# An attention kernel on one core: four buffers of exponentials, and the values' products of two key chunks issued together

## The chip, the cores and the metric

The kernel runs on one core of a Trainium2 chip. The metric is the device time of one execution in microseconds (us), median over several runs; less is better.

## The reference

The reference is one layer of a vision transformer on 4 images of 56 x 56 = 3136 tokens with hidden size 192: tokens from patches, then attention on the normalised tokens, then a quantised feed-forward part. What the change touches is the attention, with 12 heads of 16 channels:

```python
scores = jnp.einsum('bhid,bhjd->bhij', q, k) / jnp.sqrt(jnp.asarray(HEAD_DIM, hidden_states.dtype))
scores = scores + _chebyshev_bias(alphas, s, hidden_states.dtype)[None]
probs = jax.nn.softmax(scores, axis=-1)
ctx = jnp.einsum('bhij,bhjd->bhid', probs, v)
```

## The kernel before

Three phases follow each other: a token phase (to about 800 us of the span, and the row maxima of the first head group in it), the attention phase (about 800 to 6056 us), and the feed-forward phase. Only `attention_phase` is touched.

The 12 heads go in 3 groups of 4, so with 4 images there are 12 (image, group) bodies. In each body a loop runs over 7 tiles of 448 query tokens (`iteration`, L718 to L747): 84 iterations. Inside an iteration the 3136 keys go by in 25 chunks of 128, numbered k = 0 to 24. For one chunk TensorE issues three kinds of products, in an order that is written out by hand in `iteration`:

- scores (`scores`, L679): for each of the 4 heads, keys by queries, into `st_ps` [128 keys, 448 queries], bf16, two heads (a pair) per semaphore count. There are only two slots of `st_ps`, one for each pair, so the scores of pair p in chunk k wait until ScalarE has taken the exponential of pair p in chunk k - 1 (`p_done`).
- score tiles for the maxima (`score_max`, L668): the same kind of product once more, but for the **next** group's (or image's) shift, queries by keys, into `s_ps`. `s_ps` has SB = 3 banks, which tiles take in turn, so tile i waits until VectorE has read tile i - 3 (`s_read`). VectorE reduces each tile to its row maxima (`tiles`, L806, reduce at L815). There are 4 such tiles for a chunk, 100 for an iteration, in 76 of the 84 iterations. The last tile of the next-to-last body, and all 7 of the last body, have none.
- the values' products (`values`, L689): for the 4 heads of a chunk, V of 17 columns (16 channels and a column of ones that gives the sum) by the exponentials `P`, fp32, added up over all chunks in `o_ps`. Head h writes partitions 32h to 32h + 16, so the four heads sit in four column strips of the array. One fp32 product appears in the profile as two matmuls, eight for the four heads of a chunk.

ScalarE (L777 to L792) takes for each chunk two exponentials, each of one pair of heads (128 x 896), from `st_ps` into `P`, and at an iteration's end copies `o_ps` out. `P` has 2 chunk buffers.

Within a chunk the order on TensorE is: scores of pair 0; two score tiles; scores of pair 1; one score tile; the values' products of chunk k - 1 (`if k:`, L736); one score tile. After the last chunk come the values' products of chunk 24. TensorE works in the order of its instructions, so where one waits, all behind it wait.

Of the kernel before, what the change touches and what calls it, by code (L numbers as in the profile page):

```python
# [8 lines left out]
FP32 = mybir.dt.float32  # L9
BF16 = mybir.dt.bfloat16  # L10
ALU = mybir.AluOpType
ACT = mybir.ActivationFunctionType
# [13 lines left out]
TILE = 448  # L26
# [6 lines left out]
CHUNKS = -(-TOKENS // CHUNK)  # L33
# [4 lines left out]
VW = HEAD_DIM + 1  # L38
# [28 lines left out]
def hold(eng, passed, sem, value):  # L67

    eng.wait_ge(sem, value)
    eng.sem_inc(passed, 1)  # L70
# [18 lines left out]
def token_phase(nc, pat, wt, pe, wqk, wv, bias_r, alphas, key_rows, h_d, qk_d, v_d, g_d, kb_d, A0, B0, tile_max, row_max):  # L89
# [4 lines left out]
    assert UNITS - HALF_UNITS == 2 * TILES and HALF_UNITS % 2 == 0  # L94
    PER = CHUNKS * GROUP
    SLOTS = 20
    K1 = HIDDEN - 128
    with ExitStack() as ctx:
# [77 lines left out]
        def slot_tiles(p, slot):  # L176

            share = PER // 2
            return range(p * share + share * slot // SLOTS, p * share + share * (slot + 1) // SLOTS)
# [88 lines left out]
        def _(pe_):  # L268
# [45 lines left out]
            def body(u, p, more, it=None):  # L314
                def slot(j):

                    for i in slot_tiles(p, j) if it is not None else ():
                        k, h = divmod(i, GROUP)
                        pe_.wait_ge(s_read, it * PER + (i + 1))
                        nc.tensor.matmul(s_ps[:, i % 2, 0:TILE], A0[0:MAX_ROWS, h, k * CHUNK:(k + 1) * CHUNK],  # L320
# [230 lines left out]
def attention_phase(nc, ident_d, qk_d, v_d, g_d, kb_d, ctx_d, A0, B0, tile_max, row_max):  # L551
# [3 lines left out]

    PAIRS = GROUP // 2
    SB = 3
    PER = CHUNKS * GROUP
    with ExitStack() as ctx:
        def sb(name, shape, dt):  # L560
            return ctx.enter_context(nc.sbuf_tensor(name, shape, dt))

        def sem(name):
            return ctx.enter_context(nc.semaphore(name))
# [1 line left out]
        A = [A0] + [sb(f"A{g}", [128, GROUP, PADDED], BF16) for g in range(1, GROUPS)]  # L566
        B = [B0] + [sb(f"B{g}", [128, GROUP, PADDED], BF16) for g in range(1, GROUPS)]
        V = [sb(f"V{g}", [128, CHUNKS, GROUP, VW], FP32) for g in range(GROUPS)]
        P = sb("P", [128, 2, PAIRS, 2, TILE], FP32)
        ctx_sb = sb("ctx_sb", [128, TILE], FP32)  # L570
        neg = sb("neg", [128, GROUP, CHUNKS], FP32)
        shift = sb("shift", [128, 2, GROUP * CHUNKS], BF16)
# [4 lines left out]
        st_ps = ctx.enter_context(nc.psum_tensor("st_ps", [128, PAIRS, 2, 512], FP32))  # L577
        s_ps = ctx.enter_context(nc.psum_tensor("s_ps", [128, SB, 512], FP32))
        o_ps = ctx.enter_context(nc.psum_tensor("o_ps", [128, 512], FP32))
# [11 lines left out]
        st_full, p_done, pv_done, o_copied, ctx_out = (sem("a_" + n) for n in ("st_full", "p_done", "pv_done", "o_copied", "ctx_out"))  # L591
# [74 lines left out]
        @block.tensor  # L666
        def _(pe):
            def score_max(g, base, it, i):  # L668

                k, h = divmod(i, GROUP)  # L670

                if i == 0:
                    pe.wait_ge(s_read, base + 1)
                elif i >= SB:
                    pe.wait_ge(s_read, base + (i - SB + 2))
                nc.tensor.matmul(s_ps[:, i % SB, 0:TILE], A[g][0:MAX_ROWS, h, k * CHUNK:(k + 1) * CHUNK],  # L676
                                 B[g][0:MAX_ROWS, h, bass.ds(it * TILE, TILE)], start=True, stop=True).then_inc(s_full, 1)

            def scores(g, base, it, k, pair):  # L679

                j = PAIRS * k + pair
                if k >= 1:
                    pe.wait_ge(p_done, base + (j - PAIRS + 1))
                for e in range(2):
                    h = 2 * pair + e
                    mm = nc.tensor.matmul(st_ps[:, pair, e, 0:TILE], B[g][:, h, k * CHUNK:(k + 1) * CHUNK],  # L686
                                          A[g][:, h, bass.ds(it * TILE, TILE)], start=True, stop=True)
                mm.then_inc(st_full, 1)

            def values(g, n_it, k):  # L690

                if k == 0:
                    pe.wait_ge(o_copied, n_it + 1)
                pe.wait_ge(p_done, n_it * (PAIRS * CHUNKS) + (PAIRS * k + PAIRS))
                for h in range(GROUP):
                    mm = nc.tensor.matmul(o_ps[32 * h:32 * h + VW, 0:TILE], V[g][:, k, h, :], P[:, k % 2, h // 2, h % 2, :],  # L696
                                          start=(k == 0), stop=(k == CHUNKS - 1))
                mm.then_inc(pv_done, 1)

            def turn(n):  # L700

                pe.wait_ge(lo_done, n + 1)
                for s in range(2):
                    mm = nc.tensor.transpose(turn_ps[:, s * CHUNK:(s + 1) * CHUNK], shift[:, s, :], ident[:])
                mm.then_inc(turned, 1)

            def first():
                pe.sem_inc(pv_done, 1)
                pe.wait_ge(ident_cast, 1)
                pe.wait_ge(cleared, 1 + GROUPS + 2 * (GROUPS - 1))  # L710
                turn(0)
                pe.wait_ge(qk_in[1], 16 * 2 * len(PARTS_A))
                pe.wait_ge(bias_in[1], BIAS_LOADS)
                pe.wait_ge(bias_in[2], BIAS_LOADS)
                pe.wait_ge(rows_done, 1)
                for i in range(PER):
                    score_max(1, 0, 0, i)

            def iteration(g, n_it, it, mg, m_it, late=0):


                base = n_it * (PAIRS * CHUNKS)
                s_base = (n_it + 1) * PER

                def score_tiles(k, part):

                    if mg is not None and k >= late:
                        for i in ((0, 1), (2,), (3,))[part]:
                            score_max(mg, s_base, m_it, GROUP * (k - late) + i)

                for k in range(CHUNKS):
                    scores(g, base, it, k, 0)
                    score_tiles(k, 0)
                    scores(g, base, it, k, 1)
                    score_tiles(k, 1)
                    if k:  # L736
                        values(g, n_it, k - 1)
                    score_tiles(k, 2)
                    if late and k == 0:
                        turn_next()  # L740
                if mg is not None:
                    for i in range(PER - GROUP * late, PER):
                        score_max(mg, s_base, m_it, i)
                values(g, n_it, CHUNKS - 1)

            turn_next = None

            def body(b, g, n, left):
                nonlocal turn_next
                ng, nng = (g + 1) % GROUPS, (g + 2) % GROUPS  # L750
                pe.wait_ge(shift_in, n * 32 + 32)
                hold(pe, passed, v_in[g], b * 32 + 32)
                with pe.Fori(0, TILES - 1) as it:
                    iteration(g, n * TILES + it, it, ng if left else None, it + 1)

                def turn_next():
                    turn(n + 1)
                    if left == 2:

                        pe.wait_ge(qk_in[nng], (after(b, g) + (0 if nng == 0 else 1)) * (32 * len(PARTS_A)))  # L760
                        pe.wait_ge(rows_done, n + 2)

                iteration(g, n * TILES + (TILES - 1), TILES - 1, nng if left == 2 else None, 0, late=1 if left else 0)

            groups(pe, first, body)

        @block.scalar
        def _(act):  # L770
            act.wait_ge(ident_in, 16)
            nc.scalar.copy(ident[:], ident_f[:]).then_inc(ident_cast, 1)
            act.sem_inc(o_copied, 1)

            nc.scalar.activation(exp_one[:], ident_f[:, 0:1], ACT.Exp)

            def body(b, g, n, left):  # L777
                with act.Fori(0, TILES) as it:
                    n_it = n * TILES + it
                    base = n_it * (PAIRS * CHUNKS)  # L780
                    for k in range(CHUNKS):

                        if k >= 2:
                            act.wait_ge(pv_done, n_it * CHUNKS + k)
                        elif k == 0:
                            act.wait_ge(pv_done, n_it * CHUNKS + 1)
                        for pair in range(PAIRS):
                            act.wait_ge(st_full, base + (PAIRS * k + pair + 1))
                            nc.scalar.activation(P[:, k % 2, pair, :, :], st_ps[:, pair, :, 0:TILE], ACT.Exp).then_inc(p_done, 1)  # L789
                    act.wait_ge(pv_done, n_it * CHUNKS + (CHUNKS + 1))  # L790
                    act.wait_ge(ctx_out, n_it * 16 + 16)
                    nc.scalar.copy(ctx_sb[:], o_ps[:, 0:TILE]).then_inc(o_copied, 1)  # L792

            groups(act, lambda: None, body)

        @block.vector
        def _(dve):
# [10 lines left out]
            def tiles(m, fresh):  # L808
# [3 lines left out]
                for i in range(PER):  # L812
                    k, h = divmod(i, GROUP)
                    dve.wait_ge(s_full, m * PER + (i + 1))
                    nc.vector.reduce_max(tile_max[:, h, k:k + 1], s_ps[:, i % SB, 0:TILE], axis=AX.X).then_inc(s_read, 1)  # L815
                dve.wait_ge(s_read, m * PER + (PER + 1))
# [573 lines left out]
```

## Time and profile before

| | us |
|---|---|
| median of 3 runs | 6467.3 |
| the 3 runs | 6458.23, 6467.3, 6472.45 |
| the profiled execution | 6460.1 |
| its span, first to last instruction | 6460.1 |
| TensorE matmul busy | 6002.7 |
| VectorE busy | 5260.2 |
| ScalarE busy | 4046.5 |

The page states the profiled execution by its span alone, so the span stands for its time. It lies 7.2 us (0.1%) under the median and inside the range of the runs. Matmuls are pipelined and their records overlap, so "busy" of TensorE does not say that it works at its peak; where the engine waits is read from the starts of the instructions. GpSimd and the DMA queues do little in the attention phase.

### The profile page before, as it was taken

What the parts mean: (1) busy time and instruction counts of PE and PEld (TensorE: products, weight loads), DVE (VectorE), ACT (ScalarE), POOL (GpSimd) and SP (SyncE); (2) the same over time, 40 slices, a digit from 0 to 9 for tenths busy, and PEclk for the clock granted to TensorE, in tenths of its full rate; (3) what the DMA queues carried; (4) which work ended last, traced back from release to release, by engine and by line L of the source; (5) the groups of instructions that cost most, each with busy time, mean ns of one, the idle gap of its engine ahead of it and who ended that gap; (6) DMA issues with size and microseconds to landing.
All of it is one profiled execution on the core that took longest, in us unless ns stands there. A gap on an engine that the chain in (4) does not pass through costs nothing. (4 is left out here: it accounts for less than half of the span.)

```text
span 6460.1 us, 120356 instructions
## 1 busy us (share of the span) xinstructions
PE 6002.7 (93%) x36462; PEld 2119.0 (33%) x36462; DVE 5260.2 (81%) x9757; ACT 4046.5 (63%) x4877; POOL 195.1 (3%) x151
## 2 busy tenths in 40 slices
PE   7777399999999999999999999999999999999766
PEld 4333123333333333333333333333333333321344
DVE  4799498898888888988988888889889888810388
ACT  3211046666666666666666666666666666688457
POOL 2100000000000000000000000000000000000121
PEclk9899689999999999999999999999999999999877
DMA  6522620030210300300302003003003000000421
GB/s 167 124 64 65 84 33 4 4 40 4 28 15 3 41 3 5 39 4 4 40 4 29 15 3 41 3 5 39 4 4 40 4 4 5 3 5 6 135 79 41
DMA packets 180094, 199.91 MB, mean 31 GB/s; under 512 B 49809, under 2 KB 169300, under 8 KB 179860
## 3 DMA queue, kind: packets, MB, share of 16 engines
q1 hardware_dynamic: 166936, 188.12, 15.6%
q10 hardware_dynamic: 12992, 9.64, 0.6%
q8 instruction: 97, 1.59, 0.1%
q14 instruction: 69, 0.57, 0.0%
HBM read 117.87 MB, written 79.23 MB: 31 GB/s over the span
## 5 line engine op out<-in xcount | busy, mean ns | idle before, releaser
L815 DVE TENSOR_REDUCE tile_max<-s_ps 128x1 f32<-128x448 f32 x7700 | 4336.3, 619 | 584.2 <-PE s_ps L676 578.9
L789 ACT ACTIVATE P<-st_ps 128x896 f32<-128x896 f32 x4200 | 3621.8, 914 | 1547.9 <-PE st_ps L686 1541.2
L676 PE MATMUL s_ps<-B,A 126*128 (+1 forms) x7700 | 2452.8, 358 | 96.8 <-DMA B<-kb_scratch 88.0
L686 PE MATMUL st_ps<-A,B 128*128 (+1 forms) x8400 | 2268.1, 353 | 27.6 <-ACT P L789 10.8
L696 PE MATMUL o_ps<-P,V 128*17 128x448 f32 x16800 | 1987.2, 545 | 4.5 <-ACT P L789 4.5
L676 PEld LDWEIGHTS s_ps<-B,A 126*128 126x128 bf16 x7700 | 741.9, 96 | 2096.5 <-DVE tile_max L815 1453.2
L686 PEld LDWEIGHTS st_ps<-A,B 128*128 128x128 bf16 x8400 | 778.3, 98 | 814.3 <-ACT P L789 230.3
L696 PEld LDWEIGHTS o_ps<-P,V 128*17 128x17 f32 x16800 | 278.3, 95 | 768.0 <-issue 757.0
L426 DVE TENSOR_REDUCE tile_max<-s_ps 128x1 f32<-128x448 f32 x700 | 391.5, 618 | 24.3 <-PE s_ps L320 21.8
L320 PE MATMUL s_ps<-B,A 126*128 (+1 forms) x700 | 258.5, 389 | 108.5 <-DVE tile_max L426 105.3
L1041 DVE RECIPROCAL rec<-c_ps 112x48 f32<-112x48 f32 x28 | 12.7, 454 | 414.9 <-PE c_ps L984 413.7
L1129 POOL TENSOR_TENSOR h<-h,att 112x768 f32 (+1 forms) x28 | 50.6, 1809 | 5434.2 <-DVE att L1045 5394.3
L496 ACT CAST parts<-qk_ps 128x448 bf16<-128x448 f32 x84 | 44.3, 528 | 258.0 <-PE qk_ps L334 258.0
L320 PEld LDWEIGHTS s_ps<-B,A 126*128 126x128 bf16 x700 | 69.4, 99 | 302.2 <-DVE tile_max L426 278.5
L1167 PE MATMUL f_ps<-xqt,w1t 96*128 96x448 bf16 x336 | 96.1, 419 | 73.7 <-ACT act_sb L1265 70.0
L1265 ACT ACTIVATE act_sb<-f_ps,b,s 128x448 f32<-128x448 f32 x168 | 108.4, 727 | 42.8 <-DVE hc L1238 42.5
L792 ACT COPY ctx_sb<-o_ps 128x448 f32<-128x448 f32 x84 | 44.7, 533 | 130.2 <-PE o_ps L696 130.2
L984 PE MATMUL c_ps<-ident_f,cx 128*112 128x128 f32 x336 | 65.9, 373 | 54.4 <-DMA cx<-ctx_scratch 50.0
L545 POOL TENSOR_TENSOR parts<-rest,parts 128x448 bf16<-128x448 f32 x84 | 86.3, 1034 | 573.8 <-ACT parts L492 573.8
L383 DVE TENSOR_TENSOR h_sb<-tok_xt_ps,pe_sb 112x768 f32<-112x768 f32 x28 | 26.7, 952 | 89.1 <-PE tok_xt_ps L273 89.1
L332 PE MATMUL qk_ps<-xt,wqk_sb 128*128 128x448 f32 x168 | 90.1, 621 | 9.0 <-DVE rest L417 9.0
L273 PE MATMUL tok_xt_ps<-wt_sb,pat_sb 65*112 65x192 f32 x224 | 57.5, 379 | 39.0 <-DMA pe_sb<-in_pe 31.5
(119 smaller groups left out, 1621.6 us busy)
## 6 DMA issues: line engine op xcount, KB each, us to landing
qk_scratch<-parts SPq DMA_DIRECT2D x84, 336.0 KB, 2.5
A<-qk_scratch SPq DMA_DIRECT2D x72, 392.0 KB, 21.9
B<-qk_scratch SPq DMA_DIRECT2D x72, 392.0 KB, 24.8
ctx_scratch<-ctx_sb SPq DMA_DIRECT2D x84, 224.0 KB, 1.9
cx<-ctx_scratch SPq DMA_DIRECT2D x28, 672.0 KB, 5.2
v_scratch<-v_sb SPq DMA_DIRECT2D x28, 357.0 KB, 3.8
V<-v_scratch SPq DMA_DIRECT2D x12, 816.0 KB, 42.0
pe_sb<-in_pe SPq DMA_DIRECT2D x28, 336.0 KB, 4.6
```

Source lines behind the costliest of these rows:

```text
L320: nc.tensor.matmul(s_ps[:, i % 2, 0:TILE], A0[0:MAX_ROWS, h, k * CHUNK:(k + 1) * CHUNK], B0[0:MAX_ROWS, h, bass.ds(it * TILE, TILE)], star ...
L332: nc.tensor.matmul(qk_ps[:, bank, 0:TILE], wqk_sb[:, 0, m * 128:(m + 1) * 128], xt[:, p, 0, :], start=True, stop=False)
L426: nc.vector.reduce_max(tile_max[:, h, k:k + 1], s_ps[:, i % 2, 0:TILE], axis=AX.X).then_inc(s_read, 1)
L545: nc.gpsimd.tensor_tensor(parts[:, p, m, LO, :], rest[:, i, :], parts[:, p, m, MID, :], ALU.subtract).then_inc(lo_done, 1)
L676: nc.tensor.matmul(s_ps[:, i % SB, 0:TILE], A[g][0:MAX_ROWS, h, k * CHUNK:(k + 1) * CHUNK], B[g][0:MAX_ROWS, h, bass.ds(it * TILE, TILE)], ...
L686: mm = nc.tensor.matmul(st_ps[:, pair, e, 0:TILE], B[g][:, h, k * CHUNK:(k + 1) * CHUNK], A[g][:, h, bass.ds(it * TILE, TILE)], start=True ...
L696: mm = nc.tensor.matmul(o_ps[32 * h:32 * h + VW, 0:TILE], V[g][:, k, h, :], P[:, k % 2, h // 2, h % 2, :], start=(k == 0), stop=(k == CHUN ...
L789: nc.scalar.activation(P[:, k % 2, pair, :, :], st_ps[:, pair, :, 0:TILE], ACT.Exp).then_inc(p_done, 1)
L815: nc.vector.reduce_max(tile_max[:, h, k:k + 1], s_ps[:, i % SB, 0:TILE], axis=AX.X).then_inc(s_read, 1)
L984: mm = nc.tensor.transpose(c_ps[0:SUB, p, s, g * 128:(g + 1) * 128], cx[:, p, g, s * SUB:(s + 1) * SUB], ident[:])
L1167: mm = nc.tensor.matmul(f_ps[:, m % FB, 0:TILE], w1t[:, c, m * 128:(m + 1) * 128], xqt[:, c, :], start=(c == 0), stop=(c == 1))
L1265: nc.scalar.activation(act_sb[:, m, :], f_ps[:, m % FB, 0:TILE], ACT.Gelu, bias=b1[:, m:m + 1], scale=s1[:, m:m + 1]).then_inc(S["gelu_don ...
```

## The change

`P` gets four chunk buffers in place of two. The values' products are no longer issued once in each chunk from k = 1 on, but in even chunks only, from k = 2 on: those of chunks k - 2 and k - 1, one right behind the other, at the place where those of k - 1 stood. After the last chunk those of chunk 24 follow alone, as before. ScalarE's wait before it overwrites a buffer of `P` is changed to fit: from k = 4 on it waits until the values' products of chunk k - 4 are done. Nothing is added or left out of the computation.

```diff
     SB = 3
+    PB = 4
...
-        P = sb("P", [128, 2, PAIRS, 2, TILE], FP32)
+        P = sb("P", [128, PB, PAIRS, 2, TILE], FP32)
...
-                    mm = nc.tensor.matmul(o_ps[32 * h:32 * h + VW, 0:TILE], V[g][:, k, h, :], P[:, k % 2, h // 2, h % 2, :],
+                    mm = nc.tensor.matmul(o_ps[32 * h:32 * h + VW, 0:TILE], V[g][:, k, h, :], P[:, k % PB, h // 2, h % 2, :],
...
                     score_tiles(k, 1)
-                    if k:
+
+                    if k and k % 2 == 0:
+                        values(g, n_it, k - 2)
                         values(g, n_it, k - 1)
                     score_tiles(k, 2)
...
-                        if k >= 2:
-                            act.wait_ge(pv_done, n_it * CHUNKS + k)
+                        if k >= PB:
+                            act.wait_ge(pv_done, n_it * CHUNKS + (k + 2 - PB))
...
-                            nc.scalar.activation(P[:, k % 2, pair, :, :], st_ps[:, pair, :, 0:TILE], ACT.Exp).then_inc(p_done, 1)
+                            nc.scalar.activation(P[:, k % PB, pair, :, :], st_ps[:, pair, :, 0:TILE], ACT.Exp).then_inc(p_done, 1)
```

TensorE, before, one chunk in the middle of an iteration with score tiles (`s_ps` is a score tile for the maxima, `st_ps` the scores, `o_ps` the values' products, REGISTER_ALU the arithmetic for a wait):

```order
L676 MATMUL s_ps<-B,A 128x448
L696 MATMUL o_ps<-P,V 17x448 x4
L675 REGISTER_ALU
L676 MATMUL s_ps<-B,A 128x448
L683 REGISTER_ALU
L686 MATMUL st_ps<-A,B 128x448 x2
L675 REGISTER_ALU
L676 MATMUL s_ps<-B,A 128x448
L675 REGISTER_ALU
L676 MATMUL s_ps<-B,A 128x448
L683 REGISTER_ALU
L686 MATMUL st_ps<-A,B 128x448 x2
```

The same place now, from an even chunk into the odd one behind it (lines are one higher):

```order
L677 MATMUL s_ps<-B,A 128x448
L697 MATMUL o_ps<-P,V 17x448 x8
L676 REGISTER_ALU
L677 MATMUL s_ps<-B,A 128x448
L684 REGISTER_ALU
L687 MATMUL st_ps<-A,B 128x448 x2
L676 REGISTER_ALU
L677 MATMUL s_ps<-B,A 128x448
L676 REGISTER_ALU
L677 MATMUL s_ps<-B,A 128x448
L684 REGISTER_ALU
L687 MATMUL st_ps<-A,B 128x448 x2
```

What moved: the four products of a chunk's values have become eight, and in the odd chunk none stand between its score tiles. Between two blocks of values there are now 8 score tiles, in place of 4.

The second place is TensorE in an iteration without score tiles. Before:

```order
L686 MATMUL st_ps<-A,B 128x448 x4
L696 MATMUL o_ps<-P,V 17x448 x4
L686 MATMUL st_ps<-A,B 128x448 x4
L696 MATMUL o_ps<-P,V 17x448 x4
L686 MATMUL st_ps<-A,B 128x448 x4
L696 MATMUL o_ps<-P,V 17x448 x8
```

And now:

```order
L687 MATMUL st_ps<-A,B 128x448 x12
L697 MATMUL o_ps<-P,V 17x448 x8
L687 MATMUL st_ps<-A,B 128x448 x8
L697 MATMUL o_ps<-P,V 17x448 x8
L687 MATMUL st_ps<-A,B 128x448 x8
L697 MATMUL o_ps<-P,V 17x448 x12
```

What moved: scores of two chunks now stand between blocks of values, and of three chunks ahead of the first; at the iteration's end three chunks' values (22, 23 and 24) stand in a row.

## Rows read from the trace of the kernel before

**Rows 1.** The page: busy time, and the span in 40 slices.

```profile
PE 6002.7 (93%) x36462; PEld 2119.0 (33%) x36462; DVE 5260.2 (81%) x9757; ACT 4046.5 (63%) x4877; POOL 195.1 (3%) x151
...
PE   7777399999999999999999999999999999999766
...
PEclk9899689999999999999999999999999999999877
```

**Rows 2.** The page's costliest groups: busy us, mean ns of one | idle before, releaser.

```profile
L815 DVE TENSOR_REDUCE tile_max<-s_ps 128x1 f32<-128x448 f32 x7700 | 4336.3, 619 | 584.2 <-PE s_ps L676 578.9
L789 ACT ACTIVATE P<-st_ps 128x896 f32<-128x896 f32 x4200 | 3621.8, 914 | 1547.9 <-PE st_ps L686 1541.2
...
L696 PE MATMUL o_ps<-P,V 128*17 128x448 f32 x16800 | 1987.2, 545 | 4.5 <-ACT P L789 4.5
```

**Rows 3.** Timeline, one chunk with score tiles: start us, us, engine, line, operation, count.

```profile
3001.82 0.36 PE L676 MATMUL s_ps<-B,A 126*128 x1
...
3002.02 0.54 PE L686 MATMUL st_ps<-A,B 128*128 x2
...
3002.22 2.26 DVE L815 TENSOR_REDUCE tile_max<-s_ps 128x1 f32<-128x448 f32 x4 [0.25 <-PE s_ps L676]
3002.40 0.54 PE L676 MATMUL s_ps<-B,A 126*128 x2
...
3002.60 1.73 ACT L789 ACTIVATE P<-st_ps 128x896 f32<-128x896 f32 x2 [0.78 <-PE st_ps L686]
...
3003.16 0.35 PE L676 MATMUL s_ps<-B,A 126*128 x1
...
3003.44 0.95 PE L696 MATMUL o_ps<-P,V 128*17 128x448 f32 x8
3004.32 0.10 PEld L676 LDWEIGHTS s_ps<-B,A 126*128 126x128 bf16 x1 [0.74 <-DVE tile_max L815]
3004.32 0.36 PE L676 MATMUL s_ps<-B,A 126*128 x1
```

**Rows 4.** Timeline of TensorE cut at 3003.80: the first four of those eight.

```profile
3003.44 0.57 PE L696 MATMUL o_ps<-P,V 128*17 128x448 f32 x4
```

**Rows 5.** Timeline, score tiles alone before the first iteration: VectorE paces TensorE.

```profile
826.72 3.80 DVE L815 TENSOR_REDUCE tile_max<-s_ps 128x1 f32<-128x448 f32 x7
...
827.38 0.56 PE L676 MATMUL s_ps<-B,A 126*128 126x448 bf16 x1
...
849.56 4.33 DVE L815 TENSOR_REDUCE tile_max<-s_ps 128x1 f32<-128x448 f32 x8
```

**Rows 6.** Timeline, two chunks of an iteration without score tiles.

```profile
5701.29 3.46 ACT L789 ACTIVATE P<-st_ps 128x896 f32<-128x896 f32 x4 [0.27 <-PE st_ps L686]
...
5702.10 0.91 ACT L789 ACTIVATE P<-st_ps 128x896 f32<-128x896 f32 x1
...
5703.07 0.36 PE L686 MATMUL st_ps<-A,B 128*128 128x448 bf16 x1
...
5704.43 0.93 PE L686 MATMUL st_ps<-A,B 128*128 128x448 bf16 x4
...
5705.02 3.46 ACT L789 ACTIVATE P<-st_ps 128x896 f32<-128x896 f32 x4 [0.27 <-PE st_ps L686]
```

**Rows 7.** Timeline of ScalarE: the copy at the end of successive iterations.

```profile
1043.30 0.53 ACT L792 COPY ctx_sb<-o_ps 128x448 f32<-128x448 f32 x1 [1.38 <-PE o_ps L696]
1106.32 0.53 ACT L792 COPY ctx_sb<-o_ps 128x448 f32<-128x448 f32 x1 [1.38 <-PE o_ps L696]
...
5719.08 0.53 ACT L792 COPY ctx_sb<-o_ps 128x448 f32<-128x448 f32 x1 [1.14 <-PE o_ps L696]
5767.14 0.53 ACT L792 COPY ctx_sb<-o_ps 128x448 f32<-128x448 f32 x1 [1.15 <-PE o_ps L696]
```

**Rows 8.** Timeline, weight load in chunk 0 of an iteration, where no values' products stand.

```profile
1108.62 0.10 PEld L676 LDWEIGHTS s_ps<-B,A 126*128 126x128 bf16 x1 [0.44 <-DVE tile_max L815]
```

**Rows 9.** Stretches: length, busy us of PE, PEld, DVE, ACT, POOL, granted clock, DMA.

```profile
800.00:900.00 100.00, 99.71 (x390) 26.10 (x391) 94.68 (x175) 31.95 (x38) 0.00 (x0) 0.72 0.50 59
5672.00:6055.00 383.00, 364.14 (x2393) 72.92 (x2396) 0.29 (x1) 347.04 (x407) 0.00 (x0) 1.00 0.02 5
```

## The prediction

> **What bounds the kernel now.** I read the busy times first: TensorE 93%, VectorE 81%, ScalarE 63%, with TensorE at nine tenths or more and at its full clock from slice 7 to slice 37 [rows 1]. The attention phase is thus the whole case. The costliest groups then say who waits: VectorE's reduces were kept back 579 us by TensorE's score tiles, ScalarE's exponentials 1541 us by TensorE's scores, and the values' products, 16800 of them, waited 4.5 us [rows 2]. One chunk shows why. TensorE's score tile at 3001.82 is repeated at 3004.32: 2.50 us a chunk. Two bf16 matmuls in a row take 0.54 us, one 0.35, so they start 0.19 us apart. From 3001.82 to 3003.16 there are 7 such steps without a gap (1.34 us), then 0.28 to the first values' product and 0.88 to the next score tile. VectorE needs four reduces (2.26 us) and idles 0.25, ScalarE two exponentials (1.73) and idles 0.78 [rows 3]. The 0.74 us that the row at 3004.32 puts down to VectorE belongs to the weight load; the reduces were done in time, and the load has nothing to do while values run. TensorE bounds this stage by a small margin: VectorE is only 0.25 us behind.
>
> What a block of values costs: the first four matmuls run side by side in 0.57 us, all eight in 0.95 [rows 3, 4]. So a round of four takes 0.38 us, and a second chunk's values behind the first adds two rounds, 0.76 us. The block alone costs 0.28 + 0.88 - 0.19 = 0.97 us. The difference, **0.21 us, is the way in and out of the block**: 0.09 more than the usual 0.19 going in, and 0.88 - 0.76 = 0.12 coming out. The change pays it once for two chunks.
>
> An iteration with score tiles takes 63.02 us, one without 48.06 [rows 7]. Without them two chunks take 3.73 us (5701.29 to 5705.02), with ScalarE busy 3.46 and idle 0.27, so ScalarE is nearly the bound there [rows 6].
>
> **The change, stage with score tiles (76 iterations).** TensorE alone would take 2 x 2.50 - 0.21 = 4.79 us for two chunks. But VectorE gets no tile during the long block, and it can have only three in hand, because `s_ps` has 3 banks. Is three enough? From the start of the last score tile (C) ahead of the block to the moment when the first one behind it can be read: 0.28 + 0.76 + 0.88 + 0.36 + 0.04 = 2.32 us (0.04 is 3002.22 less 3002.18, VectorE's start behind the tile's end [rows 3]). A reduce takes 0.61, and in a row they start (4.33 - 0.61) / 7 = 0.53 us apart [rows 5]. That last tile may itself be issued only when the tile three before it has been read, so at most 3 tiles, 1.6 to 1.7 us of work, cover 2.32 us. Before, the same stretch was 1.56 us and three tiles covered it. So VectorE starves, and since it must do 8 reduces for two chunks (8 x 0.53 = 4.25 us), it cannot make that up within 4.79 us: 4.25 plus at least 0.65 is already 4.90.
>
> The cycle of two chunks, from the first tile behind the block (call it D, readable at 0) on. TensorE issues E three steps later, so it is readable at 0.57. VectorE then goes without a pause: F at 1.10, G at 1.63, done at 2.24. The order is D, then E F G H in the odd chunk, then A B C and the block in the even one; G's bank goes to the tile three further on, B. It may start at 2.24 + 0.05 (a read done at 826.72 + 0.61 = 827.33, the next tile starts at 827.38 [rows 5]) = 2.29, where an unhindered TensorE, 12 steps of 0.19 behind D's start at -0.40, would be there at 1.88. Then two scores and tile C (0.57), 0.28 into the block, 0.76 for the second chunk, 0.88 out, 0.36 + 0.04 until the next D is readable: 2.29 + 0.57 + 0.28 + 0.76 + 0.88 + 0.40 = **5.18 to 5.20 us, I take 5.19**, against 5.01 now (2 x 2.503). That is 0.18 to 0.19 us **longer**, though TensorE has 0.21 us less to do: some 0.4 us of waits for VectorE appear in front of score tiles. Such a wait is there already where no values stand between tiles, in chunk 0 [rows 8]. ScalarE is no party to it: 4 exponentials, 3.46 us, fit into 5.19, and with four buffers of `P` its own wait is met one whole block ahead.
>
> An iteration has 12 blocks, hence 11 such cycles: 11 x 0.185 = 2.04 us. Around its ends (the last block to the first of the next iteration) the second chunk's values come on top, and VectorE's pace hides a part: between 0 and 0.76 us; I take 0.4, the middle, as chunks 0 and 1 without values are paced by VectorE in both kernels, while the last block still delays it. Sum 2.44 x 76 = **+186 us**; its bounds from these ends alone are +155 and +213.
>
> **Stage without score tiles (8 iterations).** The scores of a pair need that pair's last exponential, and the block now stands between two chunks' scores. Let the second pair's exponential of the odd chunk end at 0. Its slot is then filled again: scores start at 0.06 (5702.10 + 0.91 = 5703.01 against 5703.07 [rows 6]) and 0.25; the block starts at 0.53, its second half at 1.29, the next scores at 2.17 and 2.36, and ScalarE can start at 2.36 + 0.35 + 0.04 = 2.75. Meanwhile it had the even chunk's two exponentials from 0 on, 1.73 us, so it **idles 1.0 us**. Two exponentials end at 2.75 + 1.73 = 4.48, and the cycle closes: 4.48 against 3.73 us. So 11 x 0.75 = 8.2 us an iteration, and at the ends between 0 and 0.75; I take 0, since there the old order too stops for the last chunk's exponentials. 8.2 x 8 = **+66 us**, bounds +66 and +72. The third and fourth buffers don't help: what ScalarE lacks is filled slots of `st_ps`, not room in `P`.
>
> Nothing else moves: SP's and GpSimd's queues are as before, no DMA is added. SP's store waits for a copy at each iteration's end, with an iteration of slack.
>
> Sum: 6460 + 186 + 66 = 6712 us against the profiled execution, which lies 7 us under the median; against the median of 6467.3 that is **6719 us, +3.9%**.
>
> **A rule against the trace.** What the rows show is 0.21 us for each way in and out of a block of column strips. The Trainium skill, TensorEngine Tiling (Array Packing), section Key Properties, says that changing the tiling mode drains TensorE. By that rule, taken alone, the change removes a drain in every pair of chunks and should be faster. The same page, section PSUM Bottleneck under Performance Considerations, says that tiling speeds up TensorE but not the reading of PSUM, which may become the bottleneck; that is the side on which I come down.
>
> **Rivals.**
> (1) *VectorE keeps up, faster.* TensorE stays the bound with score tiles and the 0.21 us is gained: 12 x 0.21 x 76 = -192 us; the other stage still loses 66, as its cause is separate. 6467 - 192 + 66 = **6341 us**. For it: VectorE idles 0.25 us a chunk, and TensorE is the engine that all wait for. Against it: three banks cover 1.7 us at most of a 2.32 us gap. It decides at the time of the second chunk's values, since the cycle is 4.43 us and that time: at 0.57 us for them the stage breaks even with 5.01, at 0.36 (one round instead of two) it comes down to 4.79. The drain rule of the Trainium skill (same page and section) is this rival's reason. Chance 0.07.
> (2) *About no change.* If the second chunk's values cost about 0.50 us, the cycle is 4.93, the score stage gains some 70 us in place of the loss, and the other stage's loss cancels it: 6455 to 6480 us. The rounds of 0.38 speak against it. Chance 0.03.
> (3) *The clock falls too.* In the last stage TensorE gets 0.75 us of new idle time in two chunks. Score tiles alone at VectorE's pace had matmuls of 0.56 us [rows 5] in a stretch with a granted clock of 0.72 [rows 9], though TensorE counted as busy; the last stage has 1.00 now [rows 9]. At 1.2 GHz all through it, scores would start 0.38 apart and a round take about 0.76 (estimates, twice the rows): 0.06 + 0.38 + 0.45 + 3.2 + 0.38 + 0.6 + 1.73 = 6.8 us a cycle, 2.3 more, 12 x 2.3 x 8 = +221 us: **6940 us**. Against it: no wait of TensorE there is longer than 0.8 us. Chance 0.05.
> (4) *Forecast*, chance 0.85.
>
> **How the numbers follow.** A measurement of this kernel tells from no change about 0.2%. Slower takes (3) and (4): 0.90; same (2): 0.03; faster (1): 0.07. Leaving (1) to (3) out leaves 0.15 out, so the range is the forecast's own. Low: ends at 0 (-31) and a second block of 0.72 instead of 0.76 (0.04 x 12 x 84 = -40): 6719 - 71 = 6648. High: ends at 0.76 (+27 and +6), and 0.02 us for each of the two hand-overs in a cycle that rows round (0.04 x 12 x 76 = +36): 6719 + 69 = 6788.
>
> **What the profile would show.** Right: iterations of about 65.5 us with and 56.3 us without score tiles; cycles of 5.19 and 4.48; VectorE idle once in two chunks, about 0.8 us (its last reduce ahead of D ends near 4.4), instead of twice 0.25; waits of about 0.3 us for VectorE before the even chunk's second tile. In the last stage ScalarE idle about 1.0 us in two chunks. All sixteen values' matmuls in some 1.7 us, rounds 0.38 apart. Wrong: a score-stage cycle of 4.8 us, rounds shorter in the second half, or a granted clock under 1.00 in the attention.

## The result, and the profile after

The changed kernel takes 6725.8 us (median of 4 runs, 6722.9 to 6735.2), the kernel before 6468.1 us in the same comparison: a ratio of 1.0404, with a 95% interval of 1.0389 to 1.0419. It is **slower by 4.0%**. The forecast was 6719 us, with a range of 6648 to 6788. The profiled execution took 6735.2 us for a span of 6733.4 us, so it lies 9 us above its own median. Its first copy at an iteration's end starts at 929.2 us, against 918.7 in experiment 2, which has the same order in that iteration, so these 9 us lie ahead of the first iteration's end. The terms below are therefore read from the iterations, not from the span.

The page of the changed kernel, busy times and the costliest groups, which answer to [rows 1, 2]:

```profile
PE 6084.3 (90%) x36462; PEld 2292.2 (34%) x36462; DVE 5136.8 (76%) x9757; ACT 4074.7 (61%) x4877; POOL 194.8 (3%) x151
...
L818 DVE TENSOR_REDUCE tile_max<-s_ps 128x1 f32<-128x448 f32 x7700 | 4213.7, 615 | 902.4 <-PE s_ps L677 902.4
L792 ACT ACTIVATE P<-st_ps 128x896 f32<-128x896 f32 x4200 | 3649.9, 917 | 1720.3 <-PE st_ps L687 1573.8
...
L697 PE MATMUL o_ps<-P,V 128*17 128x448 f32 x16800 | 1792.0, 543 | 0.0
```

VectorE's idle time ahead of a reduce has grown from 584 to 902 us, though it is "VectorE waits for TensorE" in both. Such a row alone does not say who is at fault. The timeline of the changed kernel does, here from one block of values to the next in an iteration with score tiles; it answers to [rows 3]:

```profile
3002.43 0.36 PE L677 MATMUL s_ps<-B,A 126*128 x1
...
3002.83 4.38 DVE L818 TENSOR_REDUCE tile_max<-s_ps 128x1 f32<-128x448 f32 x8 [0.83 <-PE s_ps L677]
...
3003.21 3.63 ACT L792 ACTIVATE P<-st_ps 128x896 f32<-128x896 f32 x4 [1.58 <-PE st_ps L687]
...
3003.77 0.68 PE L677 MATMUL s_ps<-B,A 126*128 x2
...
3004.67 0.84 PE L677 MATMUL s_ps<-B,A 126*128 x2
3005.14 0.10 PEld L677 LDWEIGHTS s_ps<-B,A 126*128 126x128 bf16 x1 [0.44 <-DVE tile_max L818]
...
3006.01 1.70 PE L697 MATMUL o_ps<-P,V 128*17 128x448 f32 x16
...
3007.64 0.36 PE L677 MATMUL s_ps<-B,A 126*128 x1
```

From 3002.43 to 3007.64 is 5.21 us for two chunks, against 2 x 2.503 before. Eight reduces run as one train without a pause (4.38 us), then VectorE stands for 0.83 us, while the sixteen values' matmuls run. Inside the train VectorE is the one that is waited for: two score tiles in a row take 0.54 us when nothing holds the second, but 0.68 at 3003.77 (0.14 of waiting) and 0.84 at 3004.67 (0.30). Each engine is idle in turn for want of the other. The sixteen matmuls take 1.70 us, only 0.75 more than the eight took before (0.95), that is two rounds of 0.375. A second block standing alone would have cost 0.97 us, so the way in and out is indeed paid once.

ScalarE's copies at the ends of iterations, with score tiles and (the last two) without, which answer to [rows 7]:

```profile
1060.43 0.53 ACT L795 COPY ctx_sb<-o_ps 128x448 f32<-128x448 f32 x1 [2.18 <-PE o_ps L697]
1126.05 0.53 ACT L795 COPY ctx_sb<-o_ps 128x448 f32<-128x448 f32 x1 [2.18 <-PE o_ps L697]
...
6216.31 0.53 ACT L795 COPY ctx_sb<-o_ps 128x448 f32<-128x448 f32 x1 [1.51 <-PE o_ps L697]
6272.60 0.53 ACT L795 COPY ctx_sb<-o_ps 128x448 f32<-128x448 f32 x1 [1.51 <-PE o_ps L697]
```

65.62 us with and 56.29 us without score tiles, against 63.02 and 48.12 (5719.08 to 5767.14 in [rows 7] is 48.06; the other seven took 48.11 to 48.14). So 2.60 x 76 = 198 us and 8.17 x 8 = 65 us; with 3 us more in two iterations (last section) that is 266 us. The medians show 258. From the first copy to the last, 83 iterations, the two traces differ by 261 us (929.2 to 6328.9 against 917.3 to 6055.9).

The stage without score tiles, one cycle from block to block, answers to [rows 6]:

```profile
6112.60 1.70 PE L697 MATMUL o_ps<-P,V 128*17 128x448 f32 x16
6114.24 0.93 PE L687 MATMUL st_ps<-A,B 128*128 x4
6114.82 3.34 ACT L792 ACTIVATE P<-st_ps 128x896 f32<-128x896 f32 x4 [1.14 <-PE st_ps L687]
6115.80 0.55 PE L687 MATMUL st_ps<-A,B 128*128 x2 [0.63 <-ACT P L792]
6116.61 0.55 PE L687 MATMUL st_ps<-A,B 128*128 x2 [0.26 <-ACT P L792]
6117.09 1.70 PE L697 MATMUL o_ps<-P,V 128*17 128x448 f32 x16
6118.72 0.93 PE L687 MATMUL st_ps<-A,B 128*128 x4
```

The cycle is 4.48 us (6114.24 to 6118.72) against 3.73. ScalarE works 3.34 us and is idle for 1.14, waiting for scores behind the block; TensorE in turn waits for ScalarE before the scores at 6115.80 and 6116.61, because each slot is refilled only when its exponential is done.

### The profile page after: what moved, and what is told of

It reads as the page before. It is cut to its first block and busy times, and to the rows that moved or that the text cites. A ratio compares the mean times of both kernels' runs of the same rounds, so it can differ in the third digit from the quotient of the medians.

```text
span 6733.4 us, 120188 instructions
## 1 busy us (share of the span) xinstructions
PE 6084.3 (90%) x36462; PEld 2292.2 (34%) x36462; DVE 5136.8 (76%) x9757; ACT 4074.7 (61%) x4877; POOL 194.8 (3%) x151
## 5 line engine op out<-in xcount | busy, mean ns | idle before, releaser
L818 DVE TENSOR_REDUCE tile_max<-s_ps 128x1 f32<-128x448 f32 x7700 | 4213.7, 615 | 902.4 <-PE s_ps L677 902.4
L677 PE MATMUL s_ps<-B,A 126*128 (+1 forms) x7700 | 2576.6, 359 | 221.8 <-DMA B<-kb_scratch 88.3
L697 PE MATMUL o_ps<-P,V 128*17 128x448 f32 x16800 | 1792.0, 543 | 0.0
L697 PEld LDWEIGHTS o_ps<-P,V 128*17 128x17 f32 x16800 | 382.2, 96 | 797.3 <-issue 570.0
L426 DVE TENSOR_REDUCE tile_max<-s_ps 128x1 f32<-128x448 f32 x700 | 392.4, 618 | 24.8 <-PE s_ps L320 22.3
L320 PE MATMUL s_ps<-B,A 126*128 (+1 forms) x700 | 260.8, 393 | 107.6 <-DVE tile_max L426 104.6
```

What stands on the lines that cost most here:

```text
L426: nc.vector.reduce_max(tile_max[:, h, k:k + 1], s_ps[:, i % 2, 0:TILE], axis=AX.X).then_inc(s_read, 1)
```

## The experiments

My theory had two separate parts: with score tiles, three banks in hand do not cover the long block, and VectorE's rate cannot catch up; without them, two slots of scores do not cover it, and ScalarE starves. The rivals: a cost of the buffers, a cost of the long block on TensorE itself, or one common cause.

### 1. Four buffers alone

The changed kernel with the old place of the values:

```diff
-                    if k and k % 2 == 0:
-                        values(g, n_it, k - 2)
+                    if k:
                         values(g, n_it, k - 1)
```

> Four buffers of P and ScalarE's new wait, but the values' products once in each chunk as before. Theory (all of the loss comes from where the values stand): the time of the kernel before, 6467 us within 0.2%, iterations 63.02 and 48.12 us. Rival (four buffers or the looser wait cost something by themselves, or gain): a part of the +258 us, or some us less than before in the stage without score tiles, because ScalarE waits less for its buffer.

Measured: 6461.7 us, ratio 0.9999 (0.9989 to 1.0009). The buffers and the looser wait neither cost nor bring anything: all of the loss comes from the place of the values.

### 2 and 3. The pairing in one stage at a time

```diff
-                    if k and k % 2 == 0:
+                    if mg is None:
+                        if k:
+                            values(g, n_it, k - 1)
+                    elif k and k % 2 == 0:
```

(`mg` is None in an iteration without score tiles. The second kernel has `if mg is not None` there.)

> Values of two chunks together only in the 76 iterations with score tiles; the other 8 have the old order. Theory: the changed kernel's iterations of 65.63 us there against 63.02 (+2.61 x 76 = +198) and 48.12 in the other 8: 6467 + 198 = 6665 us. Rival (one common cause in both stages, worth the same per block): the loss per block is 258 / (12 x 84) = 0.256 us, so 6467 + 0.256 x 12 x 76 = 6700 us.

> Values of two chunks together only in the 8 iterations without score tiles. Theory (the two losses are separate and add up): 8 x 8.2 = 66 us, and some 3 us more if two of these iterations again take 57.9 in place of 56.3: 6463 + 69 = 6532 us. Rival (the two stages are not independent): the rest of the changed kernel's loss that the first part did not have, by another amount than 60 to 75 us.

Measured: 6664.2 us with the pairing only beside score tiles, ratio 1.0313 (1.0296 to 1.0331), and 6529.3 us with it only in the other 8 iterations, ratio 1.0103 (1.0088 to 1.0119). The losses over the kernel before in the same comparison are 201 and 68 us, together 269 against 258 for the whole change. They add up within the spread, each with its own price for a block (201 us over 12 x 76 = 912 blocks is 0.22 us, 68 over 12 x 8 = 96 is 0.71), so one common cost for a block is ruled out. The iterations say the same: in each kernel those with the pairing take what they take in the changed kernel (65.64 and 56.27 us, within 0.02), and the others what they took before (63.02 and 48.12). The 3 us that I had added for two slow iterations in the second kernel did not come: none was slow in its trace.

### 4, 5 and 6. VectorE reads half of each tile

```diff
-                    nc.vector.reduce_max(tile_max[:, h, k:k + 1], s_ps[:, i % SB, 0:TILE], axis=AX.X).then_inc(s_read, 1)
+                    nc.vector.reduce_max(tile_max[:, h, k:k + 1], s_ps[:, i % SB, 0:TILE // 2], axis=AX.X).then_inc(s_read, 1)
```

The maximum is then taken over half of each tile's keys, so these three kernels leave out a part of the computation.

> The changed kernel, with VectorE's reduces in the attention phase reading 224 of the 448 columns of each score tile (the maximum is taken over half of the keys of a tile, so this part of the computation is left out). Theory (three banks and VectorE's pace turn a gain into a loss): VectorE's 8 reads fall from 0.53 us apart to about 0.3 (an estimate from 0.53 less half of 448 columns' share), so TensorE no longer waits for a bank; two chunks take 4.79 us, 12 x 0.21 x 76 = 192 us less than the old order, and with +65 of the other stage the time is 6467 - 192 + 65 = 6340 us. Rival (TensorE loses the time by itself in the long block, or ScalarE does): about 6726 us as the changed kernel, score iterations near 65.6.

> The kernel before with the same half reads. Theory (TensorE alone bounds the old order, 2.50 us a chunk): no change in the iterations, 63.0 us, and only the 100 tiles ahead of the first iteration and the iterations' ends get shorter, so 6440 to 6467 us. Rival (VectorE has a share in the old order's bound): clearly under that.

> Values of two chunks together in the iterations with score tiles only, and VectorE reading half of each score tile (half of the keys of a tile are left out of the maximum). Theory: score iterations of 61.2 us as in the changed kernel with half reads, 48.12 in the other 8: 6420 (old order with half reads) - 1.7 x 76 = 6291 us, the fastest so far, so the pairing is worth 2% where VectorE is not in the way. Rival (something else than the place of the values differs): about 6367 us again.

Measured: 6367.0 us for the changed order, 6419.9 us for the old one, and 6291.5 us with the pairing beside score tiles only; ratios to the kernel before 0.9848 (0.9831 to 0.9864), 0.9936 (0.9919 to 0.9952) and 0.9730 (0.9713 to 0.9746). **With shorter reads the same pairing turns from a loss of 201 us (experiment 2) into a gain of 6419.9 - 6291.5 = 128 us.** The two were measured in different comparisons; by the difference of their ratios, 0.0206, the gain is 133 us. The timeline of the changed order with half reads:

```profile
3003.27 0.36 PE L677 MATMUL s_ps<-B,A 126*128 x1
...
3004.05 3.34 ACT L792 ACTIVATE P<-st_ps 128x896 f32<-128x896 f32 x4 [1.52 <-PE st_ps L687]
...
3004.24 2.76 DVE L818 TENSOR_REDUCE tile_max<-s_ps 128x1 f32<-128x224 f32 x7 [0.18 <-PE s_ps L677]
3004.61 0.54 PE L677 MATMUL s_ps<-B,A 126*128 x2
3005.03 0.55 PE L687 MATMUL st_ps<-A,B 128*128 x2
3005.41 0.54 PE L677 MATMUL s_ps<-B,A 126*128 x2
...
3006.51 1.70 PE L697 MATMUL o_ps<-P,V 128*17 128x448 f32 x16
3008.14 0.36 PE L677 MATMUL s_ps<-B,A 126*128 x1
```

No pair of score tiles takes longer than 0.54 us now, so no tile waits for a bank; a single reduce takes 0.39 us in place of 0.61 (3003.67 in the same timeline). But the cycle is 4.87 us, not the 4.79 that I expected: the scores at 3005.03 start 0.42 behind the pair of tiles at 3004.61, not 0.38, since the slot is held by an exponential that began at 3004.05 and takes 0.92 us. ScalarE is next in line and takes 0.04 us at two places in each cycle. That is the missing part of the gain (1.7 x 76 = 129 us instead of 192), and I had not named it as late next.

The old order with half reads went further down than expected (6420 us, not 6440 to 6467). Its chunk still takes 2.50 us, so VectorE has no share in the old order's bound from chunk to chunk:

```profile
3001.18 0.36 PE L676 MATMUL s_ps<-B,A 126*128 126x448 bf16 x1
...
3003.68 0.36 PE L676 MATMUL s_ps<-B,A 126*128 126x448 bf16 x1
```

The view of the copy's line has the first and the last copy at

```profile
L792 ACT COPY ctx_sb<-o_ps x84: 532/532/534, 892.5 to 6014.7; 128x448 f32<-128x448 f32 x84
```

against 917.3 and 6055.9 before: 25 us come from the stretch up to the first copy, which holds the 100 tiles that VectorE paces, and 16 us from the rest: an iteration takes 62.90 us in place of 63.02 though its chunks have not changed, so that part lies at the ends of iterations and bodies.

### 7 and 8. Two banks in place of three

```diff
-    SB = 3
+    SB = 2
```

> The changed kernel with 2 banks of score tiles in place of 3. Theory (the tiles in hand have to cover the block): worked out as in the prediction, D E F G H A are read at 0, 0.57, 1.10, 1.63, 2.16, 2.69, tile C waits for A's read at 2.69 + 0.61 + 0.05 = 3.35, and 2.32 follow: 5.67 us for two chunks against 5.21, about 71.5 us an iteration, 6726 + 0.46 x 12.5 x 76 = 7165 us. Rival (VectorE's rate alone counts, not the banks): no change, 6726 us.

> The kernel before with 2 banks of score tiles. Theory: D at 0, tile A readable at 0.57 and read until 1.18, B waits for D's read, C for A's: 1.23, then 0.28 + 0.88 + 0.40: 2.79 us a chunk against 2.503, 70.2 us an iteration, 6463 + 0.287 x 25 x 76 = 7008 us. So three banks are just enough in the old order, and the two orders lie closer together with two banks than with three is not needed for the cause, only that both get slower. Rival (the old order does not lean on the banks at all): 6463 us.

Measured: 7251.5 us, ratio 1.1216 (1.1193 to 1.1238), for the changed order and 7087.2 us, ratio 1.0962 (1.0940 to 1.0984), for the old one. The number of banks counts in both orders. The old order with two banks, one chunk, and then the starts of two trains of reduces in the changed order:

```profile
3001.05 0.36 PE L676 MATMUL s_ps<-B,A 126*128 x1
...
3001.45 2.28 DVE L815 TENSOR_REDUCE tile_max<-s_ps 128x1 f32<-128x448 f32 x4 [0.55 <-PE s_ps L676]
3001.64 0.86 PE L676 MATMUL s_ps<-B,A 126*128 x2
...
3003.00 0.95 PE L696 MATMUL o_ps<-P,V 128*17 128x448 f32 x8
3003.88 0.36 PE L676 MATMUL s_ps<-B,A 126*128 x1
```

```profile
2999.68 4.46 DVE L818 TENSOR_REDUCE tile_max<-s_ps 128x1 f32<-128x448 f32 x8 [1.30 <-PE s_ps L677]
...
3005.45 2.81 DVE L818 TENSOR_REDUCE tile_max<-s_ps 128x1 f32<-128x448 f32 x5 [1.30 <-PE s_ps L677]
```

A chunk takes 2.83 us against the 2.79 worked out, and two chunks in the other kernel 5.77 (3005.45 less 2999.68) against 5.67. The way of working a cycle out holds with another number of banks, but it comes out short by 0.04 to 0.05 us for each chunk. The iterations took 71.05 and 72.39 us where 70.2 and 71.5 were worked out, 65 and 68 us over the 76 of them, which is most of the 79 and 87 us by which the two expectations were too low. The pairing costs 1.34 us an iteration with two banks and 2.60 with three.

What these runs leave open is a fourth bank with full reads. The working goes by banks and by VectorE's time for a tile (3 times 0.53 us). The banks were made fewer here, and the time shorter in experiments 4 to 6; that more banks alone would turn the loss round is not shown. In the kernel `st_ps`, `s_ps` and `o_ps` together take eight banks of 512 floats.

### 9. A third slot for scores, changed order

In the last body, where `s_ps` lies idle, score pair j goes to slot j % 3:

```diff
+        def slot(j):
+            return s_ps[:, 0:2, :] if j % 3 == 2 else st_ps[:, j % 3, :, :]
...
-                if k >= 1:
-                    pe.wait_ge(p_done, base + (j - PAIRS + 1))
+                ahead = 3 if third else PAIRS
+                if j >= ahead:
+                    pe.wait_ge(p_done, base + (j - ahead + 1))
+                to = slot(j) if third else st_ps[:, pair, :, :]
```

(`third` is set in the last body only; ScalarE reads from the same slots there.)

> The changed kernel, and in the last body (7 of the 8 iterations without score tiles) a third slot for scores in the idle banks of s_ps. Theory (ScalarE starves there because two filled slots don't cover the block): three slots are 2.43 us of work, but the block now has to wait for the exponential that ends 0.81 us later, so the next scores are readable at 0.87 + 0.76 + 0.88 + 0.19 + 0.39 = 3.09 and two chunks take about 4.0 us in place of 4.48: 6726 - 0.48 x 12 x 7 = 6686 us, iterations near 50.6 us against 56.28. Rival (TensorE's long block itself costs the time there): 6726 us.

Measured: 6660.9 us, ratio to the kernel before 1.0300 (1.0283 to 1.0317): 65 us less than the changed kernel, where I expected 40. ScalarE's timeline, from one idle stretch to the next:

```profile
6179.66 0.92 ACT L798 ACTIVATE P<-st_ps 128x896 f32<-128x896 f32 x1 [0.33 <-PE st_ps L692]
...
6183.33 0.92 ACT L798 ACTIVATE P<-s_ps 128x896 f32<-128x896 f32 x1 [0.33 <-PE s_ps L692]
```

and TensorE's:

```profile
6180.63 0.55 PE L692 MATMUL st_ps<-A,B 128*128 x2 [0.25 <-ACT P L798]
6181.11 1.70 PE L702 MATMUL o_ps<-P,V 128*17 128x448 f32 x16
```

The cycle is 3.67 us, not 4.0, and an iteration 47.0 us. The step that failed in this expectation: I let the whole block wait for the exponentials of chunk k - 1. Only its second half does; the first half, chunk k - 2, starts 0.48 us behind the scores and covers that wait. The idle time of 0.33 us is what then stays: 2.75 us to the next readable scores less three exponentials of 0.81. One more slot takes ScalarE's gap from 1.14 to 0.33 us, which is one exponential; the long block itself has not become cheaper. That shows the cause in this stage: it is the number of filled slots.

### 10. The third slot with the old order

The same edit with the values of one chunk at a time, everywhere.

> The old order everywhere (with four buffers), and the third slot for scores in the last body. Theory: with a third slot ScalarE no longer holds up TensorE's scores, and TensorE's own 8 x 0.19 + 2 x 0.97 = 3.46 us bound two chunks in place of 3.73: 0.27 x 12.5 x 7 = 24 us less, 6463 - 24 = 6439 us, faster than both kernels by 0.4%. Rival (ScalarE's own rate is the bound there): 6463 us.

Measured: 6439.2 us, ratio 0.9967 (0.9955 to 0.9979). The copies of successive iterations in the last body:

```profile
5810.34 0.53 ACT L800 COPY ctx_sb<-o_ps 128x448 f32<-128x448 f32 x1 [1.15 <-PE o_ps L702]
5855.23 0.53 ACT L800 COPY ctx_sb<-o_ps 128x448 f32<-128x448 f32 x1 [1.14 <-PE o_ps L702]
```

44.89 us an iteration, against 48.12 before and 47.0 with the pairing. It is the fastest kernel of this study that computes everything, 0.33% under the kernel before.

## Why the prediction was right, and where its terms were off

- **What bounds the old order.** TensorE at 2.50 us a chunk, with VectorE close behind. Shown: half reads left the chunk at 2.50 us.
- **What the pairing saves.** 0.21 us for each way in and out of a block. The sixteen matmuls took 1.70 us, as worked out, and the saving came out where VectorE was taken out of the way, less the 0.08 us that ScalarE took back. The Trainium skill, TensorEngine Tiling (Array Packing), section Key Properties, says that changing the tiling mode drains TensorE. The trace agrees in the time: with half as many changes and short reads an iteration takes 61.2 us in place of 62.9. No run here tells a drain from anything else that the way into a block costs. The same page of the Trainium skill, section PSUM Bottleneck, says that tiling does not speed up the reading of PSUM, which may become the bottleneck. Here the readers, VectorE and ScalarE, decided the result, by their waits of 0.83 and 1.14 us, though the tiles that they waited for are not the column-tiled ones.
- **Stage with score tiles.** Forecast 5.19 us a cycle, 0.4 for an iteration's ends, +186 us. Measured 5.21, then 2.60 - 11 x 0.205 = 0.35 for the ends, and +198 us. The mechanism was right; the mis-sized term is the cycle, by 0.02 us, which is 11 x 0.02 x 76 = 17 us. The miss lies ahead of tile B: its weight load starts at 3005.14, 2.31 us behind 3002.83, where 2.29 was worked out, and from there to the next tile D at 3007.64 it is 2.50 against 2.49. The eight reduces start 0.54 us apart ((4.38 - 0.61) / 7), where 0.53 was taken from the phase ahead. The 0.4 us for the ends was the middle of a range and not worked out; that it came so near is luck. VectorE's idle stretch was forecast at about 0.8 us and was 0.83; the wait before the even chunk's second tile at 0.3, and was 0.30.
- **Stage without score tiles.** Forecast 4.48 us a cycle and +66 us; measured 4.48 and +65 us. ScalarE's idle time was 1.14 rather than 1.0: I took the even chunk's two exponentials for 1.73 us, which is what two in a row take behind a pause, but behind two others they add only 3.34 - 1.73 = 1.61. The cycle does not hang on that term, as it is closed by TensorE's steps from slot to slot and the two exponentials behind the block.
- **Rivals.** Rival (1), VectorE keeps up, was not met in the given kernel; experiments 4 and 6 made it so. Its price of -192 us was too high, since ScalarE is late next and leaves 1.7 x 76 = 129. Rival (2) needed the second chunk's values in 0.50 us, and they took 0.75. Rival (3), the clock, happened for 3 us in place of 221 (below), so giving it a chance was right, and treating it as all or nothing was not. A granted clock under 1.00 in the attention was one of the prediction's own signs of being wrong, and it did show, at a size that did not matter.

What stays open: why the cycles with two banks are up to 0.05 us a chunk longer than single rows add up to, and the 8 us between the terms read from iterations (266) and the medians (258). Of these, 3 are gone when the copies are taken from first to last (261 and 2.6 us for the first iteration); the rest is within the spread of the runs.

## What to carry to other kernels

Before work on the engine that bounds the kernel is batched to save a fixed cost, count what its consumer has in hand while the batch runs: buffers times the consumer's time for one, against the whole gap from the last item ahead of the batch to the first readable one behind it. Here 3 x 0.53 us stood against 2.32 us, and a consumer with 0.25 us of slack a chunk could not catch up. Where a stage leaves banks idle, lending them to the engine that starves can be worth more than a longer batch: here it took an iteration of the last stage from 48.12 to 44.89 us, and the batch took it to 56.28.

## What was not expected of the hardware

TensorE's clock fell to its lower level, 1.2 GHz, for a few microseconds in the stage that the change thinned out. Stretches of the changed kernel, one within the iteration before and one around the fall, and the instructions of TensorE in it:

```profile
5932.00:5987.00 55.00, 43.77 (x294) 11.00 (x296) 0.00 (x0) 41.84 (x51) 0.00 (x0) 1.00 0.02 5
5988.00:5998.00 10.00, 7.58 (x35) 1.57 (x33) 0.00 (x0) 7.33 (x10) 0.00 (x0) 0.83 0.06 23
```

```profile
5990.98 0.55 PE L687 MATMUL st_ps<-A,B 128*128 x2 [0.26 <-ACT P L792]
...
5991.79 0.91 PE L687 MATMUL st_ps<-A,B 128*128 x2 [0.26 <-ACT P L792]
...
5992.63 2.97 PE L697 MATMUL o_ps<-P,V 128*17 128x448 f32 x16
```

The sixteen matmuls take 2.97 us in place of 1.70, and the two scores ahead of them 0.91 in place of 0.55. A second fall of the same kind stands in the next iteration (granted clock 0.84 from 6050 to 6060); in the rest of the stage the granted clock is 1.00, with TensorE 80% busy and no wait longer than 0.8 us. Two iterations of the eight took longer, 57.94 and 57.92 us instead of 56.28, so it cost 3 us.

The four traces whose eight last iterations all have the pairing differ: two such iterations here, two in experiment 4 (57.92 and 57.93 us), none in experiments 3 and 7. All four falls come at the same place, in front of the first block of an iteration. There the scores of three chunks stand in a row, and TensorE waits for ScalarE four times, 0.77 us and then three times 0.26 (here from 5988.60 to 5991.79). The other iterations begin in the same way and keep the full clock, so what decides it is not settled. In the old order, where one chunk's values come sooner, no iteration of this stage was slow, neither before [rows 9] nor in experiments 1, 2, 5, 6 and 8.
